# A gated cross-attention and mixture-of-experts kernel: context loads, gathers and first products in another order, and a result's store moved on ScalarE

## The chip, the cores and the metric

The kernel runs on one NeuronCore of a Trainium2 chip. The metric is the device time of one execution in microseconds (us), lower is better; a time is the median of several executions of the same program, and beside it stands one execution that the hardware profiler recorded.

The names in the profile: PE is TensorE's matmul part and PEld its loading of weights, DVE is VectorE, ACT is ScalarE, POOL is GpSimd, SP is the Sync engine, which here only issues DMAs and waits. A `q` behind a name (SPq, ACTq, DVEq) is the engine's sequencer or queue. PEclk is the clock that TensorE was granted, as a share of 2.4 GHz: it reads 1.00 or, at the lower level of 1.2 GHz, 0.50.

## The reference, cut to what matters

`x` holds 32 batches of 100 tokens with 256 features, the context 32 times 361 rows. Tokens come in 25 tiles of 128.

```python
def reference(x, ctx, g_xattn, g_ffn, ...):
    x = x + tanh(g_xattn[0]) * attention(layernorm(x), ctx, ctx)   # Q, K, V with low-rank parts, softmax, O
    x = x + tanh(g_ffn[0]) * experts(layernorm(x))                 # 8 experts, 256 -> 1024 -> 256
    x = x + tanh(g_xattn[1]) * linear_attention(layernorm(x), ctx) # (q k^T) v without softmax
    x = x + tanh(g_ffn[1]) * quantized_ffn(layernorm(x))           # 8-bit rows, ternary weights, exact gelu
    return x

def experts(x):
    score, idx = top_k(softmax(x @ gate_w.T + gate_b), 2)
    for i in range(8):                     # a later expert overwrites an earlier one:
        y = relu((x * w[:, i:i+1]) @ w1[i].T + b1[i]) @ w2[i].T + b2[i]
        out = where(w[:, i:i+1] > 0, y, out)   # each token keeps one of its two experts
    return out
```

## The kernel before, in words

The program is written engine by engine; each engine runs its instructions in the order in which they stand, and semaphores (`wait_ge`, `then_inc`) tie them together. So an order written by hand decides what waits behind what. There are three stages.

**Attention**, steps `i` of the loops over `STEPS1` (L553, L761, L1010, L1542). TensorE makes a tile's queries (`q_tile`, L696), a batch's scores (L705), turns the probabilities (L714), weighs the context rows (L725) and projects a tile (L736). ScalarE copies queries (`qT_copy`), takes exponentials and copies the turned probabilities. Ahead of batch 0 and beside it stand the one-time products: the value weights times the output weights (L781), and the output weights times the gate (L775, then L785 with its copy `og`); ScalarE scales both into `NG8` after L1018. The row scales of the layernorm come for 5, 10 and 17 batches at a time: statistics on VectorE (`stats1`), the root on GpSimd, a flip on TensorE (`scales_to_rows`, at `FLIP_STEP`), two small DMAs through memory (`regroup`, L520, L522) and a flip back (`rows_to_batches`, L666, at `BACK_STEP`).

**Experts**, `step2` of each engine, 32 slots of 128 tokens of one expert each, two to an iteration of a hardware loop whose first iterations are unrolled. The routing plan fills the first 8 slots from the first 15 tiles; the rest of the plan is worked out by VectorE (`fill`) beside slots 1 to 6. In the step of slot s, GpSimd has gathered the slot's rows (L544), VectorE normalizes them (L1486) and copies the expert's first weights out of `W1A` (L1479), TensorE makes the first product (L818), turns the next slot's rows (L675) and makes the second product (L826); ScalarE runs eight activations (L1052) into `hT`, copies the turned rows (`xsT`), and, at the head of its step, issues the store of the slot two steps back to `slot_outputs` (L1044), as soon as VectorE has scaled it (L1534). A slot without tokens skips the two products on TensorE (`pe.If`), while the other engines go through its step.

**Linear attention and quantized feed-forward**, steps over `STEPS3`, tile by tile with fixed lags. GpSimd gathers a tile's rows out of `slot_outputs` and adds them to `X` (`gather`, L582); gather t waits for gather t−2. It starts when all stores of used slots have landed (L578). VectorE takes the statistics (L1604), GpSimd the scale and shift (L587, L589, L593), ScalarE normalizes (L1101), TensorE transposes (L675), makes a batch's scores (L883), weighs (L893), turns the tile back (L937); VectorE adds the residual (L1617), and the first feed-forward product (L945) follows the quantized tile (L1089, L873). VectorE's order puts tile 5's statistics ahead of tile 0's residual. `keep_busy` are products on constants that only keep TensorE at work (L867, L869, L950).

The context is needed again in this stage: a ring of eight places (`ring3`) lies over `W1A`, on which the experts' first weights lie, and the bias row `b1_bc` lies over `W2A`. So the Sync queue waits until the experts are through: it loads places 0 and 1 after the first products of the last used slot, places 2 to 7 and the bias row behind gathers that have landed:

```python
            n_used = sp.value_load(used[0:1, 2:3], min_val=NTOK // P, max_val=SLOTS)
            ge_alone(sp, h1_done, n_used)
            load_ctx3(0)
            load_ctx3(1)
            for s in yg_in:
                sp.wait_ge(s, 16)
            ge_alone(sp, y_done, n_used)
            for b in range(2, RING3):
                t = last_tile(b) - 1
                sp.wait_ge(yg_in[t % 2], 16 * (t // 2 + 1))
                load_ctx3(b)
```

## Time and profile before

| what | value |
|---|---|
| median of 3 runs | 592.58 us (590.76 to 593.24) |
| the profiled execution | 592.94 us |
| its span, first to last instruction | 591.2 us |
| mean granted clock of TensorE | 0.976 |
| busy share of PE / DVE / ACT / POOL | 94% / 59% / 52% / 33% |
| share of the chain that ended last: PE / DVE / DMA / ACT | 75% / 8% / 5% / 3% |
| gathers of stage three, issue to landing | 5.0 us in the median |
| a context load of 745 KB, issue to landing | 4.9 us in the median |

The chain that ended last is followed back from the last instruction, at each step to what released it. Busy shares are means over three stages with different limits, so a single share says little; the stages run from 0 to about 172 us, to about 390 us, and to the end.

### The profile page before, as it was taken

How to read it: one execution, taken by the hardware profiler on the slowest of the kernel's cores; microseconds unless marked ns; L12 is line 12 of the kernel's file. 1: busy time of each engine (PE TensorE's matmuls, PEld its weight loads, DVE VectorE, ACT ScalarE, POOL GpSimd, SP SyncE). 2: the span in 40 equal slices, each digit the busy share in tenths (PEclk: the TensorE clock that was granted, in tenths of full speed). 3: DMA queues.
4: the chain of work that ended last, by engine and by line, in shares of the span. 5: the costliest groups of instructions: out<-in, count | busy, mean ns of one | idle time of the engine just before them, and what ended most of it. 6: DMA issues, size and time to landing. Idle time of an engine off the chain costs nothing.

```text
span 591.2 us, 13252 instructions
## 1 busy us (share of the span) xinstructions
PE 554.7 (94%) x4163; PEld 492.7 (83%) x4187; DVE 351.1 (59%) x1082; ACT 305.5 (52%) x801; POOL 194.1 (33%) x381
## 2 busy tenths in 40 slices
PE   9999999999999999999999999948589999999977
PEld 7888888887888889999999999938568888888856
DVE  2475555567767753333333333351479899999894
ACT  2234554554422333333333333363289899999975
POOL 3111300111351111111111111127558677776331
PEclk9899999999999999999999999978789999999999
DMA  8977699887328927111111111158956776772001
GB/s 309 377 304 277 241 291 349 276 262 200 107 79 321 347 70 307 47 37 36 36 36 36 36 36 40 39 150 251 328 166 183 201 200 194 201 187 51 28 19 37
DMA packets 33011, 98.89 MB, mean 167 GB/s; under 512 B 3850, under 2 KB 20145, under 8 KB 30017
## 3 DMA queue, kind: packets, MB, share of 16 engines
q1 hardware_dynamic: 22896, 86.41, 42.7%
q0 software_dynamic: 5264, 7.53, 6.6%
q10 hardware_dynamic: 4800, 4.31, 2.1%
q8 instruction: 28, 0.46, 0.3%
q14 instruction: 23, 0.18, 0.1%
HBM read 85.21 MB, written 13.02 MB: 166 GB/s over the span
## 4 chain that ended last, share of the span: by engine, by line
PE 75%; DVE 8%; DMA 5%; issue 4%; ACT 3%; POOL 2%; DVEq 1%; ACTq 0%; PEldq 0%
PE PS L826 16%; PE PS L818 16%; PE PS L725 7%; PE PS L705 6%; DMA X<-slot_outputs,pos_u 5%; PE PS L893 4%; PE PS L883 4%; PE PS L696 4%; PE PS L736 4%; PE PS L945 3%; PE PS L913 2%; PE PS L873 2%; PE PS L714 1%; PE PS L738 1%; PE PS L675 1%
## 5 line engine op out<-in xcount | busy, mean ns | idle before, releaser
L1052 ACT ACTIVATE WK<-PS,WK 128x128 f32<-128x128 f32 x256 | 72.6, 371 | 145.5 <-PE PS L818 111.5
L818 PEld LDWEIGHTS PS<-WK 128*128 128x128 f32 x928 | 107.3, 192 | 3.0 <-issue 2.1
L818 PE MATMUL PS<-WK 128*128 128x128 f32 x928 | 108.9, 276 | 0.2 <-DVE WK L1479 0.2
L826 PE MATMUL PS<-W2A,WK 128*128 x464 | 105.5, 380 | 2.3 <-issue 1.4
L826 PEld LDWEIGHTS PS<-W2A,WK 128*128 128x128 f32 x464 | 85.9, 190 | 14.2 <-issue 3.7
L955 ACT ACTIVATE WK<-PS 128x200 f32<-128x200 f32 (+2 forms) x162 | 50.8, 340 | 78.0 <-PE PS L725 37.3
L1479 DVE COPY WK<-W1A 128x512 f32 x128 | 49.2, 428 | 37.4 <-PE PS L818 33.6
L1534 DVE SCALAR_TENSOR_TENSOR WK<-PS,tg,b_bc 128x256 f32<-128x256 f32 x32 | 15.5, 483 | 75.8 <-PE PS L826 71.2
L893 PE MATMUL PS<-W2A,W1A 128*128 128x100 f32 (+1 forms) x384 | 49.7, 281 | 0.7 <-ACT W2A L955 0.7
L893 PEld LDWEIGHTS PS<-W2A,W1A 128*128 128x128 f32 (+1 forms) x384 | 47.5, 197 | 3.0 <-ACT W2A L955 1.3
L883 PE MATMUL PS<-W2A,W1A 128*128 128x100 f32 (+1 forms) x384 | 46.1, 270 | 1.5 <-ACT W2A L955 1.5
L883 PEld LDWEIGHTS PS<-W2A,W1A 128*128 128x128 f32 (+1 forms) x384 | 43.8, 187 | 4.2 <-ACT W2A L955 3.1
L542 POOL COPY idx_c<-tok_u 128x1 uint32 (+1 forms) x24 | 4.4, 184 | 126.8 <-DVE WK L1486 118.4
L582 POOL DMA_INDIRECT X<-slot_outputs,pos_u x25 | 40.9, 1635 | 14.9 <-issue 13.3
L955 ACT ACTIVATE W2A<-PS 128x200 f32<-128x200 f32 (+2 forms) x130 | 35.8, 324 | 16.9 <-PE PS L883 7.6
L557 POOL TENSOR_TENSOR ve<-X,eps_t 128x1 f32<-128x1 f32 x25 | 4.9, 195 | 103.5 <-DVE X L1589 103.4
L1547 DVE TENSOR_REDUCE negmax<-PS 100x1 f32<-100x361 f32 x32 | 17.0, 532 | 34.2 <-PE PS L705 34.2
L1644 DVE SCALAR_TENSOR_TENSOR W2A<-PS,inv,W2A 128x1024 f32<-128x1024 f32 x25 | 32.0, 1282 | 8.9 <-PE PS L945 8.7
L1112 ACT ACTIVATE W2A<-W2A,code_bias,rt 128x1024 f32<-128x1024 f32 x25 | 31.0, 1241 | 2.1 <-DVE rt L1632 1.9
L1614 DVE TENSOR_REDUCE rt<-W2A 128x1 f32<-128x1024 f32 x25 | 30.3, 1211 | 2.2 <-ACT W2A L1126 2.1
L725 PE MATMUL PS<-WK,W2A 128*128 128x100 f32 (+1 forms) x240 | 30.9, 278 | 0.0
L873 PE MATMUL PS<-ident_h,W2A 128*128 128x128 f16 x250 | 19.6, 222 | 10.6 <-ACT W2A L1089 10.3
(263 smaller groups left out, 1023.7 us busy)
## 6 DMA issues: line engine op xcount, KB each, us to landing
W1A<-in_ctx_pack SPq DMA_DIRECT2D x44, 745.0 KB, 4.9
W2A<-in_ctx_pack SPq DMA_DIRECT2D x20, 745.0 KB, 5.7
W1A<-in_w1m SPq DMA_DIRECT2D x8, 1024.0 KB, 9.6
W2A<-in_w2m SPq DMA_DIRECT2D x8, 1024.0 KB, 10.5
slot_outputs<-WK ACTq DMA_DIRECT2D x32, 128.0 KB, 1.7
out<-W2A SPq DMA_DIRECT2D x25, 128.0 KB, 4.3
token_rows<-X SPq DMA_DIRECT2D x2, 1290.0 KB, 9.3
token_rows<-X SPq DMA_DIRECT2D x3, 645.0 KB, 8.8
```

Of the source, the lines that this page charges most:

```text
L582: gp.indirect_dma_start(X[:, t, 0:D], None, y_dram, bass.IndirectOffsetOnAxis(pos_u[:, t:t + 1], 0), compute_op=ALU.add).then_inc(yg_in[t ...
L705: last = mm(PS[0:S, SB[b % 2], 0:SK], qT[:, k, at0:at0 + S], ring1[b % RING][:, k * SK:(k + 1) * SK], start=(k == 0), stop=(k == KC - 1))
L725: last = mm(PS[:, 4, c * S:(c + 1) * S], ring1[b % RING][0:kn, at0:at0 + P], pT[0:kn, b % 2, k, :], start=(k == 0), stop=(k == 2))
L818: last = mm(PS[:, half, c * P:(c + 1) * P], w1s[k][:, cols], xsT[:, k, :], start=(k == 0), stop=(k == KC - 1))
L826: last = mm(PS[:, 4, 0:D], hT[:, c, :], W2[:, e, c, :], start=(c == 0), stop=(c == HC - 1))
L873: last = nc.tensor.transpose(bank_h(b_, n * P)[:, c * P:(c + 1) * P], codes(src, n * P)[:, c * P:(c + 1) * P], ident_h[:, :])
L883: last = mm(PS[0:kn, 1, k * S:(k + 1) * S], ring3[b % RING3][:, c * SK + k0:c * SK + k0 + kn], xn3T[:, c, at0:at0 + S], start=(c == 0), st ...
L893: last = mm(PS[:, 2, c * S:(c + 1) * S], ring3[b % RING3][0:kn, at0:at0 + P], s1T[b % 2][0:kn, k, :], start=(k == 0), stop=(k == 2))
L955: return nc.scalar.activation(dst, src, ACT.Copy, **kw)
L1052: last = nc.scalar.activation(hT[:, n, :], PS[:, half, c * P:(c + 1) * P], ACT.Relu, bias=b1s[:, r, n:n + 1])
L1479: last = v.tensor_copy(w1s[k][:, cols], W1[:, e, k, cols])
L1644: v.scalar_tensor_tensor(hb[:, :], flat(PS[:, 4:6, :]), inv1[:, t:t + 1], b1_bc, ALU.mult, ALU.add).then_inc(hb_ready, 1)
```

## The change

Four things change. (1) The Sync queue loads all eight context places during the expert loop: place b as soon as the slots of the last expert whose weights it covers are through their first product. For this the plan writes the end slot of every expert, eight numbers in place of one (`used`). The bias row follows the last expert that it covers; no load waits for a gather any more. (2) GpSimd issues four gathers in a row and only then works out the scale and shift of the first two tiles. (3) In the attention stage's first two steps the one-time products are taken apart: the second query tile ahead of the large product, the gate's product behind it, its follower (L785) one step later; the second group's row scales flip in step 2, and VectorE spreads that group's statistics over steps 0 and 1. (4) In the expert loop ScalarE issues the store of the slot two steps back at the end of its step, behind the eight activations and the copy, no longer at its head.

```diff
-FLIP_STEP = [None, 1, 8]
-BACK_STEP = [None, 5, 14]
+FLIP_STEP = [None, 2, 8]
+BACK_STEP = [0, 5, 14]
...
-            n_used = sp.value_load(used[0:1, 2:3], min_val=NTOK // P, max_val=SLOTS)
-            ge_alone(sp, h1_done, n_used)
-            load_ctx3(0)
-            load_ctx3(1)
-            for s in yg_in:
-                sp.wait_ge(s, 16)
-            ge_alone(sp, y_done, n_used)
-            for b in range(2, RING3):
-                t = last_tile(b) - 1
-                sp.wait_ge(yg_in[t % 2], 16 * (t // 2 + 1))
+            behind_ctx = [((b + 1) * CTX - 1) // EW for b in range(RING3)]
+            for b in range(RING3):
+                if b == 0 or behind_ctx[b] > behind_ctx[b - 1]:
+                    at_end = sp.value_load(used[0:1, 2 + behind_ctx[b]:3 + behind_ctx[b]], min_val=CA, max_val=SLOTS)
+                    ge_alone(sp, h1_done, at_end)
                 load_ctx3(b)
-                if b == 5:
-                    sp.dma_start(b1_bc, b1l.partition_broadcast(P)).then_inc(b1l_in, 16)
+            at_end = sp.value_load(used[0:1, 2 + B1_LAST:3 + B1_LAST], min_val=CA, max_val=SLOTS)
+            ge_alone(sp, y_done, at_end)
+            sp.dma_start(b1_bc, b1l.partition_broadcast(P)).then_inc(b1l_in, 16)
...
-            gather(0)
-            gather(1)
-            norm_scale(0)
-            norm_shift(0)
-            gather(2)
-            norm_scale(1)
-            norm_shift(1)
-            gather(3)
+            for t in range(4):
+                gather(t)
+            for t in range(2):
+                norm_scale(t)
+                norm_shift(t)
+            gather(4)
...
             def step2(g, j):
-                if it := behind(g, j, 2, 2, SLOTS):
-                    s, _, r = it
-                    ge(act, y_ready, s + 1)
-                    act.dma_start(y_dram[bass.ds(s * P, P), :], ysb[:, r, :]).then_inc(y_stored[r], 16)
                 if it := behind(g, j, 1, 2, SLOTS):
...
                     copy(flat(xsT[:, :, :]), bank(6, D)).then_inc(xsT_ready, 1)
+                if it := behind(g, j, 2, 2, SLOTS):
+                    s, _, r = it
+                    ge(act, y_ready, s + 1)
+                    act.dma_start(y_dram[bass.ds(s * P, P), :], ysb[:, r, :]).then_inc(y_stored[r], 16)
...
-                    ins = v.tensor_scalar(used[0:1, 2:3], bcum[0:1, E - 1:E], float(CA), None, ALU.add)
+                    ins = v.tensor_scalar(used[0:1, 2:2 + E], bcum[0:1, :], float(CA), None, ALU.add)
...
-            scales_back(0)
-            stats1(1, range(4, 8))
+            stats1(1, range(4, 6))
...
-                if i == 0:
-                    stats1(1, range(8, 12))
+                if i < 2:
+                    stats1(1, range(6 + 3 * i, 9 + 3 * i))
```

TensorE at the start of the attention stage, from the row scales of batch 0 (`rs,band`) to the second batch's scores; `gT` is the turned gate, `og` its product, `MN` the query weights' product. Before:

```order
L686 MATMUL PS<-rs,band 100x1 x7
L775 MATMUL PS<-gT,W1A 128x8 [waits vo_in,gT_ready]
L775 MATMUL PS<-gT,W1A 128x8 x3
L781 MATMUL PS<-W1A 128x256 [waits mn_ready,effv_done]
L781 MATMUL PS<-W1A 128x256 x3
L785 MATMUL PS<-og,W1A 128x8 [waits og_ready]
L785 MATMUL PS<-og,W1A 128x8 x3
L696 MATMUL PS<-W2A,MN 128x128 [waits q_ready,xT_arr0]
L696 MATMUL PS<-W2A,MN 128x128 x3
L705 MATMUL PS<-W2A,WK 100x361 [waits ctx_in1,q_ready]
L705 MATMUL PS<-W2A,WK 100x361
```

Now (the changed kernel's own line numbers):

```order
L681 MATMUL PS<-rs,band 100x1 x7
L691 MATMUL PS<-W2A,MN 128x128 [waits q_ready,xT_arr0]
L691 MATMUL PS<-W2A,MN 128x128 x3
L771 MATMUL PS<-W1A 128x256 [waits effv_done,vo_in]
L771 MATMUL PS<-W1A 128x256 x3
L775 MATMUL PS<-gT,W1A 128x8 [waits gT_ready]
L775 MATMUL PS<-gT,W1A 128x8 x3
L700 MATMUL PS<-W2A,WK 100x361 [waits ctx_in1,q_ready]
L700 MATMUL PS<-W2A,WK 100x361
L781 MATMUL PS<-og,W1A 128x8 [waits og_ready]
L781 MATMUL PS<-og,W1A 128x8 x3
```

The second query tile went ahead of the large product, and the product with `og` behind the second batch's scores.

ScalarE in the expert loop's repeated part, one slot (`WK<-PS,WK` are the eight activations, `WK<-PS 128x256` is the copy of the next slot's turned rows). Before:

```order
L1044 ISA [waits y_ready]
L1044 DMA slot_outputs<-WK 128x256
L1052 ACTIVATE WK<-PS,WK 128x128 [waits h0_done,b1_ready]
L1052 ACTIVATE WK<-PS,WK 128x128 x3
L1052 ACTIVATE WK<-PS,WK 128x128 [waits h1_done]
L1052 ACTIVATE WK<-PS,WK 128x128 x3
L315 REGISTER_ALU
L955 ACTIVATE WK<-PS 128x256 [waits x_done]
```

Now:

```order
L1045 ACTIVATE WK<-PS,WK 128x128 [waits h0_done,b1_ready]
L1045 ACTIVATE WK<-PS,WK 128x128 x3
L1045 ACTIVATE WK<-PS,WK 128x128 [waits h1_done]
L1045 ACTIVATE WK<-PS,WK 128x128 x3
L316 REGISTER_ALU
L951 ACTIVATE WK<-PS 128x256 [waits x_done]
L1054 ISA [waits y_ready]
L1054 DMA slot_outputs<-WK 128x256
```

The store and its wait went from the head of the step to its end.

GpSimd at the seam (`DMA X<-slot_outputs` is a gather, the three rows behind `ve` are one tile's scale and shift). Before:

```order
L582 DMA X<-slot_outputs,pos_u 128x256 [waits y_stored1]
L582 DMA X<-slot_outputs,pos_u 128x256
L587 TENSOR_TENSOR ve<-mv,eps_t 128x1 [waits mv3_ready]
L589 TENSOR_TENSOR rs<-ve,nhalf 128x1 [waits ve3_done]
L593 TENSOR_SCALAR nb<-rs,mv 128x1 [waits rstd3_ready]
L582 DMA X<-slot_outputs,pos_u 128x256 [waits yg_in0]
```

Now:

```order
L579 DMA X<-slot_outputs,pos_u 128x256 [waits y_stored1]
L579 DMA X<-slot_outputs,pos_u 128x256
L579 DMA X<-slot_outputs,pos_u 128x256 [waits yg_in0]
L579 DMA X<-slot_outputs,pos_u 128x256 [waits yg_in1]
L584 TENSOR_TENSOR ve<-mv,eps_t 128x1 [waits mv3_ready]
L586 TENSOR_TENSOR rs<-ve,nhalf 128x1 [waits ve3_done]
L590 TENSOR_SCALAR nb<-rs,mv 128x1 [waits rstd3_ready]
```

The first tile's scale and shift stand behind two more gathers, each of which waits for an earlier one to land.

## Rows read from the trace of the kernel before

**Rows 1.** The page, the chain that ended last: share of the span by engine.

```profile
PE 75%; DVE 8%; DMA 5%; issue 4%; ACT 3%; POOL 2%; DVEq 1%; ACTq 0%; PEldq 0%
```

**Rows 2.** The chain in order of time, expert loop: start us, us, what.

```profile
225.90 3.46 PE PS L826 x16
...
233.15 3.46 PE PS L826 x16
```

**Rows 3.** Stretches: us, busy PE, PEld, DVE, ACT, POOL, then PEclk, DMA share, GB/s.

```profile
392.60:402.50 9.90, 5.04 (x43) 4.55 (x44) 5.33 (x16) 5.86 (x21) 5.71 (x7) 0.50 0.43 93
402.50:419.90 17.40, 12.62 (x112) 11.13 (x110) 3.77 (x12) 5.57 (x16) 10.24 (x15) 0.99 0.93 280
419.90:426.60 6.70, 3.85 (x18) 3.51 (x20) 3.16 (x10) 2.26 (x6) 5.42 (x10) 0.50 0.99 374
...
433.70:437.00 3.30, 3.30 (x15) 2.25 (x13) 1.65 (x6) 1.83 (x5) 2.48 (x7) 0.50 0.35 78
```

**Rows 4.** Timeline of the start (start us, us, what [idle before]); one line of tile rows_b.

```profile
26.02 1.46 PE L705 MATMUL PS<-W2A,WK 128*100 128x361 f32 x4 [0.47 <-ACT WK L955]
...
34.66 0.54 POOL L522 DMA_DIRECT2D rows_b<-token_scales  x1 [3.16 <-DMA token_scales<-rows_t]
...
44.17 0.21 PE L666 MATMUL PS<-band,rows_b 10*100 10x10 f32 x1
...
DMA to landing us min/median/max: 3.7/4.9/6.1
```

**Rows 5.** Timeline, TensorE in the third and the fifth slot.

```profile
194.46 3.72 PE L826 MATMUL PS<-W2A,WK 128*128 x16 [1.38 <-issue]
...
209.11 0.38 PE L675 MATMUL PS<-band,WK 128*128 128x128 f32 x2
210.17 3.72 PE L826 MATMUL PS<-W2A,WK 128*128 x16 [0.68 <-ACT WK L1052]
```

**Rows 6.** Timeline, the end of the expert loop.

```profile
385.79 3.62 PE L826 MATMUL PS<-W2A,WK 128*128 x16
...
390.28 0.34 ACTq L1044 DMA_DIRECT2D slot_outputs<-WK  x1
...
390.79 2.18 ACT L1052 ACTIVATE WK<-PS,WK 128x128 f32<-128x128 f32 x8 [3.60 <-DVE WK L1534]
...
394.45 1.70 POOL L582 DMA_INDIRECT X<-slot_outputs,pos_u  x1 [9.19 <-issue]
```

**Rows 7.** Timeline, GpSimd at the seam, and the line of L582 on landing.

```profile
396.45 1.55 POOL L582 DMA_INDIRECT X<-slot_outputs,pos_u  x1 [0.30 <-issue]
...
400.63 0.26 POOL L593 TENSOR_SCALAR nb<-rs,mv 128x1 f32<-128x1 f32 x1
401.06 1.62 POOL L582 DMA_INDIRECT X<-slot_outputs,pos_u  x1 [0.17 <-issue]
...
403.65 0.26 POOL L593 TENSOR_SCALAR nb<-rs,mv 128x1 f32<-128x1 f32 x1
...
DMA to landing us min/median/max: 3.8/5.0/7.9
```

**Rows 8.** Timeline, the first tiles of stage three.

```profile
403.50 1.50 PE L883 MATMUL PS<-W2A,W1A 128*128 128x100 f32 x12 [0.47 <-ACT W2A L955]
...
412.56 0.38 PE L937 MATMUL PS<-band,W2A 128*128 128x128 f32 x2
...
417.77 0.43 DVE L1604 BATCH_NORM_STATS2 st<-X 128x6 f32<-128x256 f32 x1 [4.47 <-DMA X<-slot_outputs,pos_u]
418.12 0.47 DVE L1617 SCALAR_TENSOR_TENSOR X<-PS,tg,X 128x256 f32<-128x256 f32 x1
...
421.87 0.60 ACT L1089 ACTIVATE W2A<-W2A,code_bias,rt 128x256 f32<-128x256 f32 x1 [6.34 <-DVE rt L1601]
...
423.14 2.72 PE L893 MATMUL PS<-W2A,W1A 128*128 128x100 f32 x12
...
426.08 1.15 PE L945 MATMUL PS<-w1q,W2A 128*128 128x512 bf16 x3 [0.22 <-issue]
```

More of the change, by code:

```diff
@@ L181, in flamingo_kernel @@
         used_f = sb("used_f", [1, 4])
-        used = sb("used", [1, 4], I32)
+        used = sb("used", [1, 2 + E], I32)
         id_b = sb("id_b", [P, SLOTS])
@@ L251, in flamingo_kernel @@
         b1_bc = work3(HID)
+        B1_LAST = (at[0] - 1) // EW
         PS = stack.enter_context(nc.psum_tensor("PS", [P, 8, 512], F32))
@@ L606, in _ @@
                     gp.tensor_scalar(inv1[:, t:t + 1], amx[:, t, 1:2], wdq[:, 0:1], 1.0, ALU.mult, ALU.mult).then_inc(inv1_ready, 1)
-                if (t := tile_at(step, 0)) is not None and t >= 4:
+                if (t := tile_at(step, 0)) is not None and t >= 5:
                     gather(t)
@@ L763, in _ @@
                     scores(i)
+                if i == B - 2:
+                    invert_plan(1, 400, TA, CA)
                 if i == 0:
                     scales_by_band()
-                if i == B - 2:
-                    invert_plan(1, 400, TA, CA)
-                if i in BACK_STEP:
+                    q_tile(1)
+                elif i in BACK_STEP:
                     rows_to_batches(BACK_STEP.index(i))
                 if i == 0:
+                    pe.wait_ge(vo_in, 16)
+                    pe.wait_ge(effv_done, 1)
+                    for c in range(KC):
+                        for f in range(KC):
+                            mm(PS[:, 4 + c, 0:D], eff_v[:, f, c * P:(c + 1) * P], raw_o[:, f, :], start=(f == 0), stop=(f == KC - 1))
                     pe.wait_ge(gT_ready, 1)
-                    pe.wait_ge(vo_in, 16)
                     for c in range(KC):
@@ L776, in _ @@
                     last.then_inc(og_done, 1)
-                    pe.wait_ge(effv_done, 1)
-                    pe.wait_ge(mn_ready, KC)
-                    for c in range(KC):
-                        for f in range(KC):
-                            mm(PS[:, 4 + c, 0:D], eff_v[:, f, c * P:(c + 1) * P], raw_o[:, f, :], start=(f == 0), stop=(f == KC - 1))
+                if i == 1:
                     pe.wait_ge(og_ready, 1)
@@ L788, in _ @@
                     flip_probs(i - 1)
-                if (t := STARTS_AT.get(i + 1)) is not None:
+                if i > 0 and (t := STARTS_AT.get(i + 1)) is not None:
                     q_tile(t)
@@ L1006, in _ @@
             qT_copy(0)
-            act.wait_ge(og_done, 1)
-            copy(flat(og[:, :, :]), PS[:, 3, 64:64 + KC * E]).then_inc(og_ready, 1)
+            qT_copy(1)
             for i in range(STEPS1):
@@ L1014, in _ @@
                     exps(i)
-                if (t := STARTS_AT.get(i + 1)) is not None:
+                if i > 0 and (t := STARTS_AT.get(i + 1)) is not None:
                     qT_copy(t)
                 if i == 0:
+                    act.wait_ge(og_done, 1)
+                    copy(flat(og[:, :, :]), PS[:, 3, 64:64 + KC * E]).then_inc(og_ready, 1)
                     act.wait_ge(prod_done, 2)
```

## The prediction, made before the changed kernel ran

> **What bounds the kernel now.** I read the chain that ended last first, then its stretches, then the timeline where it leaves TensorE. The chain is TensorE for 75% of the span [rows 1], so time is won only where the chain leaves it. Three stretches matter. The attention stage (to 172 us) and the expert loop (to 390) are TensorE back to back: in the loop the second product of one slot starts 7.25 us after that of the slot before (225.90 and 233.15, [rows 2]), and nothing that ScalarE, the queues or GpSimd do inside such a slot moves it. The seam behind the loop is different: from 390 to about 437 the chain runs over gathers, GpSimd's small operations and ScalarE, and TensorE's granted clock is at its lower level (0.50, 1.2 GHz) in three stretches of 9.9, 6.7 and 3.3 us [rows 3]. From 437 on all four engines are nearly full and repeat by tile, so a shift that is there at 437 stays to the end.
>
> **The change, part by part.** The sum is made against the profiled execution, 592.94 us (span 591.2 and 1.74 around it), which lies 0.36 above the median of the three runs, 592.58.
>
> *Start.* Before, the second batch's scores wait 0.47 us for ScalarE's copy of the second query tile [rows 4]. Now that tile is made ahead of the big product, so its copy is covered by it: −0.47. The same order gives part back: the wait for both finished products (L1018) now stands, on ScalarE, behind a product that TensorE makes after the second scores, and the first probabilities' copy is queued behind it; by the durations it ends about 0.25 us after TensorE would want it. Net −0.2. The statistics of tiles 6 to 11 come later on VectorE, and with them the flip of the row scales, one step later (step 2 for 1). The second of its two transfers was issued at 34.66 and landed 3.7 to 6.1 us later; shifted by the 4 us of a step it ends between 42.4 and 44.8, against a use at 44.17 that may then wait for its copy too [rows 4]. So the cost lies between 0 and 0.9; the longer figure is the larger of two, I take 0.1. Start: −0.1, ends −0.4 and +0.8.
>
> *First slots of the expert loop.* ScalarE's old order lets a slot's eight activations wait until the slot before has been scaled by VectorE and stored. VectorE is busy with the routing plan there, so in the fifth slot the second product waits 0.68 us for the activations, to 210.17, although the transposes ahead of it (start 209.11, 0.38 long) were done at 209.49 [rows 5]. With the activations first, it can start some 0.26 us behind the transposes: −0.4. In the third slot the same pattern doesn't pay: there the product waited 1.38 us for "issue" [rows 5], TensorE's own sequencer, which the change leaves. First slots: −0.4, ends 0 and −0.5. Through the 24 slots that follow at 7.25 us it stays; the store's new place there delays nothing, since its buffer is used again only two slots, 14.5 us, later.
>
> *The last store.* Of 32 slots 29 hold tokens, and GpSimd's gathers wait for the store of the 29th. It was issued at 390.28, with the eight activations of the empty 30th slot behind it, from 390.79 for 2.18 us [rows 6]. Now those activations and the next transposes' copy stand ahead of the store. They need only the end of the last real product (385.79 + 3.62 = 389.41), so they may start up to 1.0 us sooner than at 390.79, and the store goes out at about 392.1: 1.8 us later (ends 1.5 and 2.7, the latter if they start no sooner). GpSimd's first gather then moves from 394.45 to 396.25. This part alone is a loss.
>
> *Gathers in a row.* Before, GpSimd issued two gathers, then the first tile's shift (L593, at 400.63), the third gather at 401.06, the second shift at 403.65, and so on; VectorE sat 4.47 us for the sixth gather, to 417.77 [rows 7, 8]. VectorE's order is fixed, so the first tile's residual (L1617), whose operand TensorE had ready after 412.56 + 0.38, started at 418.12 only [rows 8]. A gather lands 3.8 us after its issue at best, 5.0 at the median, 7.9 at worst [rows 7]; the slow ones lie beside context loads, which the old order released in that very stretch (DMA share 0.93 and 0.99, [rows 3]). With the eight contexts loaded during the expert loop, where each load has the queues nearly to itself, I take 4 us. By that and by GpSimd's spacing (2.0 us from gather to gather, 394.45 to 396.45, and 2.85 us for a gather and one tile's scale and shift, 401.06 to 403.91): gathers at 396.25, 398.25, 400.55 and 402.45, the first shift done at 405.3 (before 400.89), the second at 406.45, the third at 409.4, the sixth gather issued at 409.6 and landed by 414. So the first tile starts 4.4 us later, and the stall for the sixth gather is gone.
>
> *TensorE on the first tiles.* Its second piece of filler products (L869), released by the first tile's statistics, ends at about 403 by these times; the first scores (403.50 before) start at 407.15, 1.85 us behind the shift, for the normalized tile, its transposes and their copy. Here the clock counts. It stood at 0.50 from 392.6 to 402.5, after TensorE had been nearly idle and until some 4 us into the filler [rows 3]. In the new order the filler comes in two short pieces with an idle stretch behind, so I take the first scores at 1.2 GHz: 2.7 us instead of 1.5, by the twelve matmuls at 423.14 in the second slow stretch [rows 3, 8]. With the old durations from there (two batches' scores and weightings, two transposes, filler), the first transposed output is done at 417.0 and the residual starts at 417.4: 0.7 us sooner than at 418.12. From the residual to the quantized tile 3.75 us pass as before (418.12 to 421.87), so 421.15. But TensorE, which stood without work from the fourth batch's scores to the quantized tile, and so at 0.50 from 419.9 to 426.6 [rows 3], now works to about 421.2 and stays at 1.0. The first feed-forward product ended at 427.23 (426.08 + 1.15, [rows 8]); now transposes, one weighting and that product take 2.8 us from 421.8: 424.6, **−2.6 us**. This row decides, since all later steps follow from it in the same pattern.
>
> The Trainium skill (TensorE: Matmul & The Clock Gate, section "Part 1: The HAM clock gate") says that the array's default state is the throttled one and that activity releases it. By that rule the first scores are slow, which the sum has; without it the seam would gain 1.2 us more.
>
> *Third slow stretch.* TensorE was busy for 3.3 us at 0.50 from 433.7, work of 1.65 us at 1.0 [rows 3]. Whether it comes again depends on how the same short idle falls; its ends are 0 and −1.6, VectorE hides part of it, and I take −0.6.
>
> *At nothing:* the wider write of the slot counts (one element to eight, the same single operation), the extra register loads and waits on the Sync queue (it waited for the loop's end anyway, and TensorE never waits for its loads there), the bias row's load (before the loop's end instead of in the seam).
>
> **Sum:** −0.1 − 0.4 − 2.6 − 0.6 = −3.7, so 592.94 − 3.7 = **589.2 us**.
>
> **Rivals.**
> *The wait only changes its name (592.2).* If the first tile, now 4.4 us later, holds back everything as long as the sixth gather did (residual at 418.1) and TensorE still falls idle before the quantized tile, the 2.6 and the 0.6 shrink to some 0.2; the first slots' 0.4 and the start's 0.1 remain: 592.94 − 0.7 = 592.2. For it: 0.7 us at the residual is a thin margin. Against it: the idle of TensorE that led to the slow clock came from the sixth gather and not from the first.
> *Slower (595.0).* The mechanism is the late store. With the store at its late end (2.7), and gathers of 5.0 us although no load runs beside them, the first shift is done at 407.35, 2.05 us later than in the sum. The slow clock then takes in the first weighting as well (+1.2), and the residual starts at 420.7 for 418.12. If TensorE is again caught at 0.50 behind it, the first feed-forward product ends 2.6 us later than before: 592.94 + 2.6 − 0.5 = 595.0. It decides once the residual starts later than 418.12. For it: the store is certain to be later. Against: 5.0 is a median taken beside loads.
> *The clock is kind (587.0).* If the filler holds the clock up for the first scores (−1.2 more) and the third slow stretch doesn't come (−1.6 for −0.6): 589.2 − 2.2 = 587.0. Against it: TensorE has less work, not more, ahead of those scores.
> *The loads aren't early after all.* The last three wait for the slots of the sixth expert, the earlier ones for earlier experts. If that were the loop's last slot, they would go out at about 386 and land by 392, ahead of the first gather: the sum stands.
>
> **How the numbers follow.** The sum's case has a chance of 0.60, with a range of its own of 587.9 to 591.0 (start and first slots −0.9 to +0.8, the product −1.8 to −3.5); the same wait under another name 0.21; slower 0.09; the kind clock 0.10. The range that leaves out 2 in 10 is 586.8 to 592.5: it reaches down to the kind clock and up into the second case, and leaves out the slower one. About 0.5%, 3.0 us, is what a measurement of this kernel can tell from no change, so the line lies at 589.6. Of the sum's 0.60 some 0.40 lie below it; with the kind clock faster is 0.50. Of the slower case 0.05 reach past 595.5. The rest, 0.45, is the same.
>
> **What would show it.** Right: the first gather 1.5 to 2.7 us later against the end of the last product; gathers landing in about 4 us; the first residual near 27.9 us behind that end (before 28.7); one slow stretch of the clock less, between the first tile's transposed output and its feed-forward product; the fifth slot's second product right behind its transposes. Wrong: VectorE still waiting over 2 us for the sixth gather, a clock of 0.50 when the first feed-forward product runs, or the transposed row scales late in batch 5.

## The result and the profile after

The changed kernel takes 587.16 us in the median of 11 executions (584.69 to 592.40), the kernel before 592.85 on the same chip (11 executions). The ratio is 0.9915, 95% interval 0.9888 to 0.9941: by the ratio 5.0 us faster, where 3.7 were forecast. The profiled execution took 587.77 us, its span is 586.0 (before 591.2).

So that each part has its own number, I cut both traces at the same five places of TensorE's work: the start of the first batch's scores, of the seventh batch's scores, of the loop's last real second product, the end of the first feed-forward product, and the end of the span.

| stretch | before, us | after, us | change | forecast |
|---|---|---|---|---|
| up to the first scores | 16.58 | 16.43 | -0.15 | 0 |
| first to seventh batch's scores (start) | 31.63 | 33.52 | **+1.89** | -0.1 |
| to the last second product (loop) | 337.58 | 336.68 | **-0.90** | -0.4 |
| to the end of the first feed-forward product (seam) | 41.44 | 36.67 | **-4.77** | -2.6 |
| to the end | 163.97 | 162.70 | **-1.27** | -0.6 |
| span | 591.2 | 586.0 | -5.2 | -3.7 |

(The time up to the first scores lay between 14.4 and 16.6 us in the fourteen traces of this study, whatever was edited; it is left out of all comparisons below.) All four terms differ from the forecast, and the start has the other sign.

**The start.** The timeline of TensorE after the change (start us, us, line, [idle before]), at the sixth batch's scores (L700):

```profile
40.59 1.38 PE L700 MATMUL PS<-W2A,WK 128*100 128x361 f32 x4
44.26 0.21 PE L661 MATMUL PS<-band,rows_b 10*100 10x10 f32 x1 [2.29 <-DMA rows_b<-token_scales]
44.40 0.63 PE L709 MATMUL PS<-band,WK 100*128 100x100 f32 x3
44.82 1.96 PE L691 MATMUL PS<-W2A,MN 128*128 128x128 f32 x8
```

The transposed row scales (L661, before L666 at 44.17 in [rows 4]) start at the same time as before, but TensorE was there 2.29 us earlier and stood still. Behind the idle time the query tile (L691) takes 1.96 us for 1.08 elsewhere: the granted clock was 0.57 from 44.2 to 48.2 (stretch after, in the columns of [rows 3]).

```profile
44.20:48.20 4.00, 3.94 (x17) 3.58 (x18) 2.42 (x11) 1.50 (x5) 0.32 (x1) 0.57 0.94 392
```

The two transfers went out where the forecast had them (GpSimd's timeline after):

```profile
32.29 0.78 POOL L517 DMA_DIRECT2D token_scales<-rows_t  x1 [1.32 <-DVE rows_t L1157]
38.84 0.54 POOL L519 DMA_DIRECT2D rows_b<-token_scales  x1 [5.77 <-DMA token_scales<-rows_t]
```

What I had not seen is why TensorE was early. In the kernel before, its clock was low here too. Timeline and stretches of before (busy PE, PEld, DVE, ACT, POOL, then PEclk, DMA share, GB/s), which were not among the rows read:

```profile
17.87 1.49 PE L686 MATMUL PS<-rs,band 128*100 128x1 f32 x16
19.23 1.04 PE L775 MATMUL PS<-gT,W1A 128*128 128x8 f32 x8
20.12 3.33 PE L781 MATMUL PS<-W1A 128*128 128x256 f32 x8
```

```profile
19.00:20.20 1.20, 1.20 (x14) 1.20 (x13) 0.67 (x4) 0.00 (x0) 0.00 (x0) 1.00 0.93 391
20.20:24.00 3.80, 3.80 (x14) 3.17 (x13) 2.82 (x12) 0.93 (x3) 0.00 (x0) 0.55 0.99 406
```

TensorE is busy all through 20.2 to 24.0, and at half its clock; the big product takes 3.33 us. In the new order it takes 1.89 at 1.00 (stretch after), and no slow stretch stands there.

```profile
20.00:24.00 4.00, 4.00 (x24) 3.27 (x24) 2.08 (x8) 1.20 (x4) 0.00 (x0) 1.00 0.98 400
```

So the new order had won 2.1 us by the sixth batch's scores (26.28 us behind the first batch's before, 24.16 after), and the row scales took it back with more.

**The seam.** Timeline after, all engines, from the last real second product to the first feed-forward product:

```profile
386.63 3.62 PE L822 MATMUL PS<-W2A,WK 128*128 x16
...
390.39 2.18 ACT L1045 ACTIVATE WK<-PS,WK 128x128 f32<-128x128 f32 x8 [2.36 <-PEq L841]
392.25 0.34 ACTq L1054 DMA_DIRECT2D slot_outputs<-WK  x1
...
395.49 1.70 POOL L579 DMA_INDIRECT X<-slot_outputs,pos_u  x1 [9.39 <-issue]
...
404.14 0.26 POOL L590 TENSOR_SCALAR nb<-rs,mv 128x1 f32<-128x1 f32 x1
...
405.10 0.44 PE L670 MATMUL PS<-band,W2A 128*128 128x128 f32 x2 [1.77 <-ACT W2A L1098]
406.01 2.39 PE L879 MATMUL PS<-W2A,W1A 128*128 128x100 f32 x12 [0.47 <-ACT W2A L951]
...
412.63 0.43 DVE L1600 BATCH_NORM_STATS2 st<-X 128x6 f32<-128x256 f32 x1 [2.42 <-DMA X<-slot_outputs,pos_u]
416.06 0.48 DVE L1613 SCALAR_TENSOR_TENSOR X<-PS,tg,X 128x256 f32<-128x256 f32 x1 [3.01 <-PE PS L933]
...
420.85 1.58 PE L889 MATMUL PS<-W2A,W1A 128*128 128x100 f32 x12
422.27 1.03 PE L941 MATMUL PS<-w1q,W2A 128*128 128x512 bf16 x4
```

The sixth gather's statistics run at 412.63 instead of 417.77 [rows 8], and the first residual (L1613) waits 3.01 us for TensorE and no more for that gather. The weighting ahead of the feed-forward product takes 1.58 us instead of 2.72. Stretches of after:

```profile
400.00:403.00 3.00, 3.00 (x31) 2.87 (x29) 1.05 (x4) 0.00 (x0) 2.70 (x3) 0.50 0.66 120
403.00:406.40 3.40, 1.15 (x10) 0.74 (x9) 1.22 (x4) 1.43 (x3) 2.89 (x8) 1.00 0.30 42
406.40:409.80 3.40, 3.40 (x23) 3.38 (x23) 0.24 (x1) 0.61 (x4) 3.05 (x5) 0.50 0.28 43
409.80:427.00 17.20, 15.38 (x132) 13.72 (x131) 8.30 (x24) 8.56 (x24) 11.07 (x20) 1.00 0.74 202
```

Of the three slow stretches of [rows 3] the second and the third are gone; a short one at the first scores is new, where the forecast had it. The DMA share is 0.28 to 0.74 from 400 on, where before it was 0.93 and 0.99 from 402.5 on.

Behind the seam 1.3 us are won by the fourth tile's residual, where the third slow stretch of before stood. What follows nearly cancels: some 0.5 us are lost on the way, and 0.4 are won at the end, where before has a fourth slow stretch (0.51 from 573.5 to 577.0) and the changed kernel none.

### The profile page after: what moved, and what is told of

Its sections match the earlier page's. It is cut to its first block, busy times and chain, and to the rows that moved or that the text cites. A ratio compares the mean times of both kernels' runs of the same rounds, so it can differ in the third digit from the quotient of the medians.

```text
span 586.0 us, 13297 instructions
## 1 busy us (share of the span) xinstructions
PE 553.9 (95%) x4186; PEld 490.6 (84%) x4187; DVE 351.5 (60%) x1082; ACT 305.2 (52%) x801; POOL 193.8 (33%) x381
## 3 DMA queue, kind: packets, MB, share of 16 engines
q0 software_dynamic: 5264, 7.53, 6.8%
## 4 chain that ended last, share of the span: by engine, by line
PE 77%; DVE 7%; DMA 6%; issue 4%; ACT 3%; POOL 2%; DVEq 0%; POOLq 0%; ACTq 0%; PEldq 0%
PE PS L814 18%; PE PS L822 17%; PE PS L720 6%; PE PS L700 6%; PE PS L879 5%; PE PS L889 4%; PE PS L731 4%; PE PS L691 3%; DMA X<-slot_outputs,pos_u 3%; PE PS L941 2%; PE PS L909 2%; PE PS L670 2%; PE PS L869 2%; DVE rt L1610 1%; PE PS L709 1%
## 5 line engine op out<-in xcount | busy, mean ns | idle before, releaser
L720 PEld LDWEIGHTS PS<-WK,W2A 128*128 128x128 f32 (+1 forms) x240 | 28.4, 191 | 0.3 <-ACT WK L951 0.3
```

Source lines behind the costliest of these rows:

```text
L720: last = mm(PS[:, 4, c * S:(c + 1) * S], ring1[b % RING][0:kn, at0:at0 + P], pT[0:kn, b % 2, k, :], start=(k == 0), stop=(k == 2))
```

## The experiments

All twelve variants beside the two kernels, with the cuts of the table above. "Gather" is from the start of the last second product to the first gather's issue, "seam" from the same start to the end of the first feed-forward product, as above; ratio to the kernel before, timed on the same chip.

| kernel | ratio, 95% interval | start | loop | gather | seam | rest |
|---|---|---|---|---|---|---|
| before | 1 | 31.63 | 337.58 | 8.66 | 41.44 | 163.97 |
| after | 0.9915, 0.9888 to 0.9941 | 33.52 | 336.68 | 8.86 | 36.67 | 162.70 |
| a_flip1 | 0.9840, 0.9815 to 0.9865 | 29.51 | 336.62 | 8.86 | 36.69 | 162.83 |
| a_narrow | 0.9905, 0.9872 to 0.9938 | 31.20 | 336.70 | 8.85 | 37.71 | 161.89 |
| a_old_start | 0.9896, 0.9874 to 0.9917 | 31.64 | 336.71 | 8.86 | 35.69 | 164.59 |
| a_store_head | 0.9875, 0.9851 to 0.9898 | 32.39 | 337.64 | 7.72 | 35.81 | 161.87 |
| a_fill2 | 0.9931, 0.9898 to 0.9964 | 31.73 | 336.70 | 8.86 | 35.71 | 164.28 |
| a_ctx_late | 0.9955, 0.9913 to 0.9998 | 33.40 | 336.61 | 9.23 | 39.71 | 162.97 |
| a_gath_old | 0.9888, 0.9836 to 0.9940 | 32.98 | 336.64 | 8.86 | 34.71 | 164.25 |
| b_fill | 1.0001, 0.9967 to 1.0034 | 31.64 | 337.58 | 8.68 | 38.15 | 163.63 |
| b_ctx | 0.9895, 0.9861 to 0.9928 | 31.64 | 337.69 | 7.72 | 34.62 | 164.87 |
| b_gath | 0.9915, 0.9890 to 0.9940 | 31.65 | 337.47 | 8.76 | 37.80 | 164.38 |
| best1 | 0.9816, 0.9789 to 0.9843 | 29.51 | 336.69 | 7.72 | 35.83 | 162.57 |
| best2 | 0.9813, 0.9788 to 0.9838 | 29.51 | 336.76 | 7.72 | 34.60 | 163.62 |

The stretches are of one execution each. The loop repeats to 0.2 us between kernels that share it, and so does the start where the row scales come in time; seam and rest do not, since they hang on when transfers land and where the clock falls.

### The start: the row scales (a_flip1) and the old start (a_old_start)

```diff
-FLIP_STEP = [None, 2, 8]
+FLIP_STEP = [None, 1, 8]
...
-            stats1(1, range(4, 6))
+            stats1(1, range(4, 8))
...
-                if i < 2:
-                    stats1(1, range(6 + 3 * i, 9 + 3 * i))
+                if i == 0:
+                    stats1(1, range(8, 12))
```

> The changed kernel with the row scales turned at the end of step 1 again instead of step 2 (and, to have them ready, VectorE's statistics of tiles 4 to 7 ahead of the loop and 8 to 11 in step 0). Theory: the start of the changed kernel loses 2.29 us because the row scales' two transfers, begun one step later, land at about 44.1 while TensorE wants them at 41.9, and another 1.6 us because the granted clock is 0.50 behind that idle time. Begun 4 us sooner they land near 40.4, so both go: the fifth batch's weighting follows without a gap, and the time is 3.5 to 4 us under the changed kernel's 587.16, near 583.4. Rival: the idle time only moves (to VectorE's longer row of statistics in step 0, or the transfers are slower there): less than 1 us is won, 586.2 to 587.5.

582.62 us in the median, a little below the theory's 583.4. Timelines of a_flip1, GpSimd and TensorE:

```profile
26.77 0.78 POOL L517 DMA_DIRECT2D token_scales<-rows_t  x1 [2.40 <-DVE rows_t L1157]
31.84 0.54 POOL L519 DMA_DIRECT2D rows_b<-token_scales  x1 [4.29 <-DMA token_scales<-rows_t]
...
38.91 1.38 PE L700 MATMUL PS<-W2A,WK 128*100 128x361 f32 x4
40.22 0.21 PE L661 MATMUL PS<-band,rows_b 10*100 10x10 f32 x1
40.36 0.48 PE L709 MATMUL PS<-band,WK 100*128 100x100 f32 x3
40.69 1.08 PE L691 MATMUL PS<-W2A,MN 128*128 128x128 f32 x8
```

The second transfer landed at 38.6, ahead of its use at 40.22: no idle time ahead of L661, and the query tile takes 1.08 us. The start is 2.1 us shorter than before and 4.0 shorter than in the changed kernel; all other stretches are the changed kernel's. The late row scales are shown as the cause.

a_old_start is the changed kernel with the hunks of the start left out (FLIP_STEP and BACK_STEP, the order of the first products on TensorE and ScalarE, the statistics).

> The changed kernel with the whole start of the kernel before (order of the first products, of the query tiles, of the statistics and of the row scales), and the seam, the loads and the store as changed. Theory: the new start loses 1.3 to 1.5 us on balance (2.3 won by its order, 3.9 lost to the late row scales), so without it the time is about 585.8. Rival: the 0.84 us by which the last product of the expert loop is later is lost in the loop or by the loads, and the start is even: 587 to 588.

586.22 us, nearer to the theory's number than to the rival's, and a start of 31.64, that of before. Against it the changed kernel's start takes 1.9 us more. In the other kernels with the late row scales (a_store_head, a_fill2, a_ctx_late, a_gath_old) the start took 31.7 to 33.4, so the new start costs between 0.1 and 1.9 us. All five waited 1.7 to 2.8 us for the row scales; what differs is whether the clock fell behind the wait: it did in the changed kernel, a_ctx_late and a_gath_old, and not in a_store_head and a_fill2.

### Why the clock fell in the old start (a_narrow)

On top of a_flip1, the gate's narrow product moves ahead of the second query tile (the same lines go from their place behind the large product):

```diff
                     scales_by_band()
+                    pe.wait_ge(vo_in, 16)
+                    pe.wait_ge(gT_ready, 1)
+                    for c in range(KC):
+                        for k in range(KC):
+                            last = mm(PS[:, 3, 64 + c * E:64 + (c + 1) * E], wo_nat[:, k, c * P:(c + 1) * P], gT[:, k, :], start=(k == 0), stop=(k == KC - 1))
+                    last.then_inc(og_done, 1)
                     q_tile(1)
...
```

> The changed kernel with the row scales turned at step 1 (as a_flip1) and one more move: the eight narrow products of the gate (128x8) stand directly behind the sixteen one-column products of the scales again, ahead of the second query tile. Theory: the granted clock fell to 0.50 from about 20 to 24 in the kernel before because TensorE ran 24 matmuls of 1 to 8 columns in a row; put back together they bring the slow stretch again, the big product takes some 3.3 us instead of 1.9, and the time is 1 to 2 us above a_flip1: 583.6 to 584.6. Rival: the clock fell for another reason (the wait for the query tile's copy, or by chance): no slow stretch there, 582.6.

586.25 us. Timeline and stretch of a_narrow:

```profile
16.20 1.49 PE L681 MATMUL PS<-rs,band 128*100 128x1 f32 x16
17.55 1.04 PE L767 MATMUL PS<-gT,W1A 128*128 128x8 f32 x8
18.44 1.95 PE L691 MATMUL PS<-W2A,MN 128*128 128x128 f32 x8
20.18 2.79 PE L777 MATMUL PS<-W1A 128*128 128x256 f32 x8
```

```profile
18.40:22.00 3.60, 3.60 (x15) 3.24 (x15) 0.64 (x3) 1.09 (x4) 0.00 (x0) 0.53 0.99 410
```

The slow stretch is back at the same place, with no idle time of TensorE ahead of it, and the start is 1.69 us longer than a_flip1's. Every trace with the two narrow groups in a row (before, a_old_start, b_fill, b_ctx, b_gath, a_narrow) takes 31.2 to 31.65 us for the start; none of those that keep them apart and have their row scales in time takes more than 29.51. So 1.7 of the 2.1 us that the new order wins are this slow stretch. The remaining 0.4 are near the wait of 0.47 us for the second query tile's copy [rows 4], which a_narrow doesn't have. The median is above the theory's range, 3.6 us over a_flip1's, and that isn't explained: the profiled execution took 584.18, 2.1 us over a_flip1's, and what its seam loses (first scores of 2.73 us, 37.71 for 36.69) its rest wins back.

### The store (a_store_head)

The changed kernel with the four lines of the store back at the head of `step2`, ahead of the activations.

> The changed kernel with ScalarE's store of a slot's result at the head of a step again, ahead of the activations. Theory: the first slots of the expert loop lose their 0.5 us again, and the first gather starts only 0.2 us sooner against the end of the last product (8.66 us behind the start of that product instead of 8.86): about 587.5. Rival, as the prediction had it: the store is 1.8 us sooner and all of the seam with it, which is worth more than the 0.4: near 585.8.

584.40 us, below both numbers and nearer to the rival's; its interval overlaps the changed kernel's. The trace gives both sides of the move. The loop is 0.96 us longer (337.64 for 336.68). ScalarE's queue and GpSimd, a_store_head:

```profile
390.81 0.34 ACTq L1041 DMA_DIRECT2D slot_outputs<-WK  x1
...
394.04 1.74 POOL L579 DMA_INDIRECT X<-slot_outputs,pos_u  x1 [8.25 <-issue]
```

The last product started at 386.32, so the store goes out 4.49 us behind it (after the change 5.62) and the first gather 7.72 (8.86). I had expected 8.66, the figure of before; there the gather came 4.17 us behind its store [rows 6], here 3.23, since no context loads run beside it. So the store's move gains 0.96 us in the loop and costs 1.14 at the gathers: it is worth nothing by itself. The lower median is not explained by it; in this trace the clock did not fall behind the wait for the row scales (start 32.39).

### The clock at the first scores (a_fill2)

```diff
-            keep_busy(18)
+            keep_busy(42)
```

> The changed kernel with 42 instead of 18 filler products of TensorE behind the first tile's statistics, so that they last until about 406 instead of 403.3. Theory: the first scores ran at a granted clock of 0.50 because of the idle time ahead of them; without it they take 1.4 us instead of 2.39, and the seam's chain, which runs over them, ends about 0.8 us sooner: 586.3. Rival: the chain there hangs on the gathers, or the filler ends later than the first transposes want TensorE: 587.0 to 588.

587.74 us, no gain; the rival has the number, though not for its reason. Timelines of a_fill2, then of a_old_start, whose seam is the changed kernel's without the extra filler:

```profile
404.18 1.51 PE L879 MATMUL PS<-W2A,W1A 128*128 128x100 f32 x12 [0.47 <-ACT W2A L951]
...
426.08 2.54 PE L879 MATMUL PS<-W2A,W1A 128*128 128x100 f32 x12
428.42 1.58 PE L941 MATMUL PS<-w1q,W2A 128*128 128x512 bf16 x4
```

```profile
402.88 0.44 PE L670 MATMUL PS<-band,W2A 128*128 128x128 f32 x2 [1.60 <-ACT W2A L1096]
403.79 1.50 PE L878 MATMUL PS<-W2A,W1A 128*128 128x100 f32 x12 [0.47 <-ACT W2A L950]
```

In a_fill2 the first scores ran at full clock and the seam is 0.96 us shorter, but another slow stretch came at 426, and the rest is 1.58 longer. a_old_start, a_gath_old, b_ctx and best2 show the same exchange: first scores of 1.5 us, then a rest of 163.6 to 164.9 instead of the 161.9 to 162.8 of after, a_flip1, a_store_head, a_narrow and best1. That the filler made the first scores fast isn't shown: in a_old_start they were as fast behind 1.60 us of idle time, and the traces with the seam of after took 1.50 (a_old_start), 1.88 (a_flip1), 2.12 (best1), 2.32 (a_store_head), 2.39 (after) and 2.73 us (a_narrow). The filled gap brought nothing; whether it moved the slow stretch stays open.

### What the seam gains by (a_ctx_late, a_gath_old, b_ctx, b_gath)

a_ctx_late is the changed kernel with the old Sync queue code, a_gath_old the changed kernel with the old order of gathers; b_ctx and b_gath are the kernel before with one of the two alone.

> The changed kernel with the eight contexts and the bias row loaded as in the kernel before (two at the loop's end, six behind the gathers). Theory: early loads are what let the gathers land in 3.9 us; with loads beside them the sixth gather lands 2 us or more later, the first residual waits for it past 418, TensorE falls idle and to a clock of 0.50, and most of the seam's gain is gone: 590 to 591.5. Rival: the order of the gathers alone brings it: 587 to 588.

> The changed kernel with GpSimd's gathers in the order of before (two, then the first tile's scale and shift, and so on). Theory: with the loads out of the way the old order is nearly as good: the first shift is 3 to 4 us sooner, the sixth gather is issued at about the same time as before and lands in 4 us, and the time is 586.5 to 588. Rival: the gathers in a row are what brings the sixth gather in time: 589.5 or more.

> The kernel before with one part of the change alone: the contexts of the eight places and the bias row are loaded during the expert loop (with the wider write of the slot counts that this needs). Theory: these loads are what the seam gains by. The first gather comes 0.9 us sooner behind its store, gathers land in some 4 us, and the first feed-forward product ends 34.5 to 37 us behind the start of the loop's last product instead of 41.44: 586 to 588.5. Rival: the parts are needed together (loads and gathers in a row): 590.5 or more.

> The kernel before with one part of the change alone: four gathers in a row ahead of the first two tiles' scales and shifts, and the fifth behind them; the loads as before. Theory: the stall of the first residual can be taken away from either end, by early loads or by gathers that are issued sooner; alone, the gathers in a row bring the sixth gather some 1 to 2 us sooner though loads still run beside them, and the first feed-forward product ends 39 to 40 us behind the start of the loop's last product instead of 41.44: 590 to 591. Rival: without the early loads the order is worth nothing (the first tile is later and the sixth gather lands as late as before): 592.3 to 593.5.

Measured 588.82, 585.11, 585.94 and 587.71 us. All four came below the ranges of their theories, b_gath's by 2.3 us, b_ctx's by less than 0.1, and none within its rival's; a_ctx_late's lies between the two. The early loads alone win 6.2 us (4.3 to 8.2 by the interval), as much as or more than the whole change; the gathers in a row alone 5.0 (3.6 to 6.5); both together, without the new start (a_old_start, which has the store's move too), 6.2 (4.9 to 7.5). The two cure the same stall and do not add. Timelines, b_ctx first, then b_gath:

```profile
408.77 1.61 POOL L579 DMA_INDIRECT X<-slot_outputs,pos_u  x1 [0.17 <-issue]
...
412.56 0.43 DVE L1601 BATCH_NORM_STATS2 st<-X 128x6 f32<-128x256 f32 x1 [0.20 <-DMA X<-slot_outputs,pos_u]
412.90 0.47 DVE L1614 SCALAR_TENSOR_TENSOR X<-PS,tg,X 128x256 f32<-128x256 f32 x1
...
419.10 1.03 PE L942 MATMUL PS<-w1q,W2A 128*128 128x512 bf16 x4
```

```profile
411.65 0.43 DVE L1602 BATCH_NORM_STATS2 st<-X 128x6 f32<-128x256 f32 x1 [5.33 <-DMA X<-slot_outputs,pos_u]
414.16 0.43 DVE L1602 BATCH_NORM_STATS2 st<-X 128x6 f32<-128x256 f32 x1 [1.86 <-DMA X<-slot_outputs,pos_u]
414.50 0.47 DVE L1615 SCALAR_TENSOR_TENSOR X<-PS,tg,X 128x256 f32<-128x256 f32 x1
```

In b_ctx the sixth gather (408.77) lands in 3.8 us and VectorE waits 0.20 for it; the residual starts 27.39 us behind the start of the last product (385.51). Before it was 32.33, after the change 29.43, in b_gath 30.58 (last product 383.92), where loads still slow the gathers (5.33 us of waiting for the fifth) but they are issued sooner. b_ctx also has the store at the head of the step; a_gath_old, which differs from the changed kernel by the order alone, has 27.48. With early loads the old order is thus the better one up to the residual, since the first tile comes sooner: 2.0 us sooner here, of which 0.9 are the first scores' clock (1.50 us for 2.39). The changed kernel makes the first tile wait for two more gathers and no longer needs to. In time it is a draw: best2 against best1 below.

For a_ctx_late the theory's direction holds in the trace (seam 39.71 for 36.67), its size is smaller (588.82 for 590 to 591.5), and its interval overlaps the changed kernel's. The timeline has the sixth gather's statistics at 417.29 and the residual right behind.

```profile
417.29 0.43 DVE L1604 BATCH_NORM_STATS2 st<-X 128x6 f32<-128x256 f32 x1 [2.01 <-DMA X<-slot_outputs,pos_u]
417.63 0.47 DVE L1617 SCALAR_TENSOR_TENSOR X<-PS,tg,X 128x256 f32<-128x256 f32 x1
```

### The clock behind the late residual (b_fill), inconclusive

```diff
                 if (t := tile_at(step, 4)) is not None:
+                    if t == 0:
+                        keep_busy(40)
                     pe.wait_ge(xq_ready, t + 1)
```

> The kernel before with one edit: 40 filler products of TensorE ahead of its wait for the first quantized tile, in the 5.4 us in which it stood idle. Theory: what the late residual cost was mostly the clock behind it. With the filler the transposes, the weighting and the first feed-forward product behind the wait run at 1.0 instead of 0.50, and that product ends 2 to 2.6 us sooner though the residual is as late as before: 590 to 590.8. Rival: the chain hangs on the residual and on VectorE behind it, and the clock there is covered: 592.3 to 593.2.

592.80 us in ten executions (587.20 to 595.82), no change. The profiled one was among the two fastest (587.61) and does not speak for the others: there the sixth gather landed 1.4 us sooner behind the loop's last product than in the trace of before. Its timeline also shows that the edit was too small:

```profile
415.27 2.40 PE L633 MATMUL PS<-ones_b 128*128 128x128 bf16 x40
419.46 0.28 PE L873 MATMUL PS<-ident_h,W2A 128*128 128x128 f16 x2 [1.79 <-ACT W2A L1091]
```

The 40 products last 2.40 us at the full clock, not the 4.3 that I had read from a slow stretch, and leave TensorE idle ahead of the wait. In the traces the price of the clock can be read: from the start of the residual to the end of the first feed-forward product 9.1 us pass before, at 0.50, and 7.2 in b_fill, at 1.00, as in the changed kernel (7.2) and in b_gath (7.2), which has no extra filler. So the clock was worth 1.9 us there. Whether the filler kept it up, and what it costs in the median, stays open.

### Two versions that beat both kernels (best1, best2)

best1 is a_flip1 with the store behind the activations in the first eight steps of the loop only, and ahead of them in all others; best2 is that with the old order of gathers.

```diff
             def step2(g, j):
+                if not (isinstance(g, int) and g < 4):
+                    store_slot(g, j)
...
+                if isinstance(g, int) and g < 4:
+                    store_slot(g, j)
...
-            steps(act, step2, 2, SLOTS, ends=1, head=2)
+            steps(act, step2, 2, SLOTS, ends=1, head=4)
```

> The changed kernel with the row scales turned at step 1 (as a_flip1), and ScalarE's store behind the activations only in the first eight steps of the expert loop, ahead of them in all later ones. Theory: the first slots keep their 0.9 us, and the last store is 1.1 us sooner with the gathers, the first scores and the first feed-forward product: 1 us under a_flip1, near 581.5. Rival: the gain at the store is given back at the first scores or by the clock: 582.6.

> As best1, and GpSimd's gathers in the order of the kernel before. Theory: with the contexts loaded early the gathers in a row are of no use; the old order has the first tile's shift 1.7 us sooner behind the loop's end, and the first feed-forward product 1 to 2 us sooner, so 580 to 581.5. Rival: what is sooner there is lost to a slow stretch of the clock behind it (as in the trace of a_gath_old): the same as best1.

581.03 and 581.48 us, 10.9 and 11.1 us under the kernel before by the ratios. best1 has the loop's 336.69 and the gather's 7.72 together, which no kernel above has; best2 wins another 1.2 us in the seam and loses 1.0 of it in the rest.

## Why the prediction was right, and where not

**Right in sign and in the main mechanism.** The stall for the sixth gather went, the residual came to wait for TensorE, the second slow stretch went with it, and the seam's gain stayed to the end. The first six gathers landed in 3.8 to 4.0 us (4 taken), most of the first scores ran at 1.2 GHz, and the fifth slot's second product started right behind its transposes (TensorE's timeline after; before [rows 5]):

```profile
210.35 0.38 PE L670 MATMUL PS<-band,WK 128*128 128x128 f32 x2
210.92 3.72 PE L822 MATMUL PS<-W2A,WK 128*128 x16 [0.20 <-issue]
```

The Trainium skill (TensorE: Matmul & The Clock Gate, section "Part 1: The HAM clock gate"), cited for slow first scores, says that the throttled clock is the default and activity releases it. The trace of the changed kernel agrees, with 2.39 us for the first scores close behind 1.77 us of idle time. As a forecast of these scores the runs don't bear it out: behind 1.60 us of idle time they took 1.50 us in a_old_start and 1.88 in a_flip1.

**The total is in part luck.** 587.16 lies 0.4 us inside the stated range's lower end of 586.8, because errors cancelled: the start came out 2.0 us worse than forecast, the loop, the seam and the rest together 3.3 us better. a_flip1, which takes the start's loss away and leaves the other stretches as they are, ran in 582.62, below that range.

**Start: -0.1 forecast, +1.89 measured, wrong in sign and outside its ends.** Two steps failed, and the first made the second costly. "Net −0.2" priced the new order of products by one wait of 0.47 us; its real worth in a_flip1 is 2.1 us. Of these, 1.7 are the clock, by a_narrow: the old order held it at 0.55 for 3.8 us in which TensorE was busy throughout. I had read clock stretches at the seam alone. Then "against a use at 44.17" took the use from the old timeline. The landing was bounded well (42.4 to 44.8; it came at 44.2), but with 2.1 us won the use had moved to about 42. A wait of 2.29 us and a slow stretch that cost 1.7 us more followed.

**First slots: -0.4 forecast, -0.90 measured, outside its ends (0 and -0.5).** The mechanism was right and the term too small: I priced the fifth slot alone. The steps between second products also shrank for the second slot (7.56 to 7.34 us) and the fourth (7.53 to 7.34), and for the fifth by 0.58.

**The last store: 1.8 us later forecast, 1.13 measured, and the first gather only 0.2 later.** I let the store wait until the eight activations and the copy were done. The queue issued it at 392.25, while the activations still ran (390.39 + 2.18 = 392.57) and before the copy behind them had begun (392.41). And the first gather followed its store 0.93 us sooner (3.24 us for 4.17), since no context loads ran beside it, as in b_ctx with the early loads alone (3.22): a gain of the early loads that I had left out at this place.

**Seam to the first feed-forward product: -2.6 forecast, -4.77 measured.** The residual was forecast 27.9 us behind the end of the last product and came 25.8 behind it (416.06 - 390.25). Of these 2.1 us, 1.6 are the first gather (0.2 later, not 1.8); the rest are 0.1 to 0.2 at each later step. From the residual to the product the forecast held: 7.2 us taken and measured, 9.1 before. So the mis-sized term is the late store, and with it the time at which the first tile starts. What the sum put down to the gathers in a row, the early loads do alone (b_ctx); that with them the old order brings the residual sooner still (27.48 us behind the start of the last product in a_gath_old, 29.43 here) was not in the sum.

**Third slow stretch: -0.6 forecast with ends 0 and -1.6, -1.27 measured.** Within its ends, in the one execution profiled. It is not gone for good: in a_fill2, a_old_start, a_gath_old, b_ctx and best2, whose first scores run fast, a slow stretch begins 22 to 23 us behind their start; in b_gath one stands there behind slow first scores.

**Rivals.** The wait under another name did not come: the residual had 3.4 us between the sixth gather's statistics and its own start. The slower case's mechanism, the late store, was there and small. The kind clock came by half, without the third stretch but with slow first scores. The loads were early indeed: the last two contexts went out at 379.4 and 379.8 and had landed by 387.8, ahead of the first gather (395.49); b_ctx shows what they are worth.

## What to carry to other kernels

When an edit makes an engine earlier, move the time of use of every transfer it waits for by the same amount before you call a later transfer harmless. Read the granted clock for the whole span, also where the engine is fully busy, since a busy share of 1.0 at half the clock looks like work. And test each part of a change alone: here two cures of one stall did not add, and a third part gave back some of what they won.

## What the runs showed of the hardware that was not expected

- The clock fell with TensorE busy throughout: behind sixteen matmuls of one column and eight of eight columns in a row (granted clock 0.53 from 18.4 to 22.0 in a_narrow, 0.55 from 20.2 to 24.0 in before; all six traces with this order), and in none of the eight traces in which a query tile (128 columns) and the large product (256 columns) stood between the two groups.
- ScalarE's queue issued a transfer 0.3 us before the activations ahead of it had ended (392.25 against 392.57 in the changed kernel).
- With the same code in the seam the first scores took 1.50 to 2.73 us in six traces, and one kernel's executions differ by 2 to 9 us; whether by the clock or by when transfers land was not separated.
